# Adding bilinear corners on the vector engine instead of inside the transposes, tile by tile

### What is the reference?

```python
out = v00 * (1 - wx_) * (1 - wy_) + v01 * wx_ * (1 - wy_) + v10 * (1 - wx_) * wy_ + v11 * wx_ * wy_
return jnp.moveaxis(out, 1, -1)
...
sampled = bilinear_sample(feature_map, sampling_points)
keys = jnp.einsum('bnpc,dc->bnpd', sampled, W_k)
values = jnp.einsum('bnpc,dc->bnpd', sampled, W_v)
```

### Which lines change?

Two small tuples name tiles by their number in the pair. In the tiles 0, 2, 3, 4, 6 and 7, VectorE adds all four corners after the multiply (one add of 512 elements a partition, then one of 256, for each half), and TensorE transposes one plane, four transposes to a tile. In the tiles 5, 8, 11 and 12, VectorE does the first of the two adds, and TensorE accumulates two planes, eight transposes to a tile. The other six tiles (1, 9, 10, 13, 14 and 15) are as before. The adds work in place in `wbuf`, and each waits for the instruction before it through a semaphore of VectorE's own (`link`); other streams of VectorE may be issued in between.

```diff
+ALL_ADDED = (0, 2, 3, 4, 6, 7)
+ROWS_FIRST = (5, 8, 11, 12)
...
             def sample_T(i, g, gated):
 
+                corners = 1 if g in ALL_ADDED else 2 if g in ROWS_FIRST else 4
+
...
-                        for k in range(4):
+                        for k in range(corners):
                             last = mm(st[:, (2 * h + q) * 128:(2 * h + q + 1) * 128],
                                       wbuf[h][:, k, 2 * q:2 * q + 2, :].rearrange("p s c -> p (s c)"), id_sb[:, :],
                                       is_transpose=True, start=(h == 0 and q == 0 and k == 0),
-                                      stop=(h == 1 and q == 1 and k == 3), skip_group_check=True)
+                                      stop=(h == 1 and q == 1 and k == corners - 1), skip_group_check=True)
                     last.then_inc(sT_filled, 1)
...
-                    tt(wbuf[h][:, :, :, :].rearrange("p k s c -> p s k c"),
-                       G[:, pts, :].rearrange("p s (k c) -> p s k c", c=C),
-                       wg.unsqueeze(3).to_broadcast([128, PT // 2, 4, C]), ALU.mult).then_inc(weighed, 1)
+                    ins = tt(wbuf[h][:, :, :, :].rearrange("p k s c -> p s k c"),
+                             G[:, pts, :].rearrange("p s (k c) -> p s k c", c=C),
+                             wg.unsqueeze(3).to_broadcast([128, PT // 2, 4, C]), ALU.mult)
+                    if t in ROWS_FIRST or t in ALL_ADDED:
+                        yield from link(ins)
+                        ins = tt(wbuf[h][:, 0:2, :, :], wbuf[h][:, 0:2, :, :], wbuf[h][:, 2:4, :, :], ALU.add)
+                    if t in ALL_ADDED:
+                        yield from link(ins)
+                        ins = tt(wbuf[h][:, 0, :, :], wbuf[h][:, 0, :, :], wbuf[h][:, 1, :, :], ALU.add)
+                    ins.then_inc(weighed, 1)
                     yield
```

### Where does the old version spend its time?

One profiled execution on the slowest core, in us unless ns is written; L12 is line 12 of the kernel. 1 busy time (PEld: TensorE's weight loads), 2 busy tenths in 40 slices (PEclk: granted clock), 3 DMA queues, 4 the chain that ended last, 5 costly groups with the idle time before them and its releaser, 6 DMA issues.

```text
span 4029.7 us, 99415 instructions
## 1 busy us (share of the span) xinstructions
PE 3502.9 (87%) x37664; PEld 2987.6 (74%) x37664; DVE 2700.2 (67%) x4544; ACT 2246.6 (56%) x5233; POOL 2176.1 (54%) x2052
## 2 busy tenths in 40 slices
PE   3567989899898999989899998989989898998887
PEld 2456878777787877778787777877777787787776
DVE  1257686767767686776768677686767768677753
ACT  1234656566555665656565565656656565665554
POOL 0377665555655465565655556555555556557500
PEclk9977999999999999999999999999999999999998
DMA  5785738466473746648384664837557383743200
GB/s 184 231 280 155 245 101 262 132 199 200 138 240 100 246 148 190 213 122 254 101 249 143 189 214 121 255 99 238 157 181 216 115 263 103 234 137 89 74 4 6
DMA packets 680765, 687.76 MB, mean 171 GB/s; under 512 B 75530, under 2 KB 598078, under 8 KB 663742
## 3 DMA queue, kind: packets, MB, share of 16 engines
q1 hardware_dynamic: 581950, 412.22, 33.4%
q0 software_dynamic: 98304, 268.57, 21.9%
HBM read 405.90 MB, written 274.73 MB: 169 GB/s over the span
## 4 chain that ended last, share of the span: by engine, by line
PE 59%; DVE 20%; ACT 9%; issue 7%; POOL 2%; DMA 1%; SPq 1%; ACTq 0%; DVEq 0%; POOLq 0%
PE st L453 12%; PE yb L614 10%; PE hb L599 9%; PE xa L385 5%; DVE wbuf L1063 4%; PE kv L468 4%; DVE kv_sb L1063 4%; PE cb L510 3%; PE xa L407 3%; ACT hid L927 3%; PE st L385 2%; POOL gath L359 2%; PE cb L497 2%; PE cb L566 2%; PE cb L385 2%
## 5 line engine op out<-in xcount | busy, mean ns | idle before, releaser
L359 POOL DMA_INDIRECT gath<-corner_map,idx x2048 | 2175.9, 1062 | 1635.4 <-DVE wbuf L1063 712.6
L1063 DVE TENSOR_TENSOR wbuf<-gath,w 128x1024 f32<-128x1024 f32 x512 | 613.2, 1222 | 246.2 <-PE st L453 178.2
L927 ACT ACTIVATE hid<-hb 128x512 f32<-128x512 f32 x1024 | 554.4, 593 | 311.9 <-PE hb L599 306.6
L614 PE MATMUL yb<-hid,w 128*64 128x128 f32 x8192 | 597.5, 291 | 113.9 <-ACT hid L927 95.2
L453 PE MATMUL st<-id_sb,wbuf 128*128 128x128 f32 x4096 | 570.1, 299 | 76.3 <-issue 36.9
L614 PEld LDWEIGHTS yb<-hid,w 128*64 128x64 f32 x8192 | 467.6, 143 | 210.1 <-ACT hid L927 147.1
L599 PE MATMUL hb<-xgT,w 64*128 64x128 f32 x8192 | 618.2, 288 | 0.0
L599 PEld LDWEIGHTS hb<-xgT,w 64*128 64x128 f32 x8192 | 519.7, 191 | 103.9 <-issue 99.7
L453 PEld LDWEIGHTS st<-id_sb,wbuf 128*128 128x128 f32 x4096 | 511.9, 155 | 104.8 <-issue 77.8
L385 PE MATMUL xa<-id_sb,img 128*128 128x128 f32 x2048 | 350.2, 298 | 141.3 <-ACT rows L713 80.2
L713 ACT ACTIVATE sampT<-st 128x512 f32<-128x512 f32 x256 | 152.9, 597 | 553.0 <-PE st L453 550.8
(11 more groups left out here) (188 smaller groups left out, 4352.1 us busy)
## 6 DMA issues: line engine op xcount, KB each, us to landing
corner_map<-rows SPq DMA_DIRECT2D x224, 1024.0 KB
img<-x_dram SPq DMA_DIRECT2D x128, 1024.0 KB
gath<-corner_map,idx POOLq DMA_INDIRECT x2048
corner_map<-rows SPq DMA_DIRECT2D x32, 960.0 KB
out_dram<-outb SPq DMA_DIRECT2D x32, 256.0 KB, 3.0
interp_sb<-interp_dram SPq DMA_DIRECT2D x1, 1024.0 KB
w<-w_dram SPq DMA_DIRECT2D x1, 512.0 KB
w<-w_dram SPq DMA_DIRECT2D x2, 252.0 KB
```

Of the source, the lines that this page charges most:

```text
L359: pool.indirect_dma_start(gath[s][:, p, :], None, corner_maps[par].rearrange("y x c -> (y x) c"), bass.IndirectOffsetOnAxis(idx[par][:, g, ...
L614: last = mm(yb[a * C:(a + 1) * C, 0:128], w2[:, e * C:(e + 1) * C], hid[a][:, n, :], start=(h == 0 and n == 0), stop=(h == 1 and n == 3))
L927: nc.scalar.activation(hid[a][:, :, :].rearrange("p n f -> p (n f)"), hb[a][:, :], ACT.Relu).then_inc(h_relu, 1)
L1063: return V.tensor_tensor(out_, a, b, op)
```

### How long did it take before?

| what | value |
|---|---|
| time, median of 3 | 4031.87 us (4019.63 to 4037.24) |
| profiled execution: its time / its span | 4031.52 us / 4029.7 us |
| TensorE matmul busy (PE) | 3502.9 us, 87% |
| TensorE weight loads busy (PEld) | 2987.6 us, 74% |
| VectorE busy (DVE) | 2700.2 us, 67% |
| ScalarE busy (ACT) | 2246.6 us, 56% |
| GpSimd busy (POOL) | 2176.1 us, 54% |
| mean granted TensorE clock | 0.943 |

### What happened to the run time?

The edit hardly moved the run time (+0.45%).

The changed kernel takes 4044.7 us (median of 19 runs, 4033.7 to 4057.43) against 4028.39 us (19 runs, 4018.49 to 4039.27): the ratio is 1.0045, with a 95% interval from 1.0032 to 1.0057. The kernel is slower by about 18 us. The forecast was 3945 us, from 3870 to 4040.

The account below looks back on a forecast made before the run. TensorE was taken to bound most of the kernel (59% of the chain): 4032 - 196 us of transposes + 80 us of adds = 3916 us, and 30 us given back for lost slack made 3945 us, range 3870 to 4040.

Parts of the forecast that it names:

- the 30 us given back for lost slack: Whole kernel: both engines lose slack and meet more often, VectorE above all around the softmax averages; 30 us added.
- 85% of 231 us of transposes counts, 196 us: TensorE's sampling: 1664 removed transposes save about 231 us; by their 85% share on the chain, 196 us counts.
- 26% of the adds count, 80 us: VectorE's adds, 303 us over 16 pairs: 26% lies on the chain, like the multiply beside them, costing about 80 us.
- Tiles 0 to 7 get everything: Six changed tiles there gain fully: VectorE has 6 us free a step against 2.2 us of adds; 8, 11, 12 little.
- The rival: Where VectorE is full, adds stretch steps: 150 us on the path, 92 us saved, 4090 us; slower given 0.14.

### Why was the prediction wrong?

**Main cause.** VectorE's adds cost about as much as the transposes save. With the transposes taken out and no adds the kernel took 3888.8 us, 131 us under the 4020.3 us of the kernel before measured beside it; with the adds as well it took 4016.1 us, 127 us more. (These two kernels had 32 idle transposes of TensorE put ahead of the loop, which does away with the side effect named next.) What makes the change slower and not equal is a side effect: taking instructions out of TensorE's code ahead of its loop moved the head of the loop to a place where TensorE stops a second time in each round. That costs 24 us, the difference between the changed kernel (ratio 1.0045) and the same one with the 32 idle transposes (0.9986); 48 idle transposes put ahead of the loop of the kernel before brought the same stop there, and 31 us. So the forecast of 87 us less had the saving too large by 65 us and the adds too small by 47, and left out the 24 us; the 30 us given back for lost slack cover part of this.

Where the adds cost is read from the steps, a step being the time from the first sampling transpose of one tile to that of the next. With both kernels shifted, the adds make a pair 8.3 us longer, and 7.6 of these lie in three steps of 16: 1.7 us in that of tile 1, 3.1 in that of tile 5 and 2.8 in that of tile 11. About half is waiting: TensorE's wait grew by 1.07 us in the first and 2.37 us in the second, and the third is 0.71 us longer at full clock. The other half, an estimate by what is left, is half clock, whose time in a pair rises from 28 to 38 us.

- *TensorE bounds most of the kernel, so 85% of 231 us of transposes counts, 196 us.* The mechanism held, the term was too large: 131 us by itself. The price of 0.139 us was busy time divided by count, which holds transposes at half clock and the tail of each tile's last one. At full clock 16 take 1.97 us and 8 take 1.09 us, 0.11 us each, and the steps of tiles 8 and 12 became 0.88 us shorter with eight fewer; so 1664 are worth 183 us, and 85% of that is 156 us. I count the rest to waits that now end the steps (the step of tile 11 gained nothing from its eight fewer transposes, 13.89 us with and without them) and to half clock (22 us a pair before, 28 with the fewer transposes); how much each takes was not separated.
- *26% of the adds count, 80 us, as for the multiply beside them.* This is the step that failed. An average share of the chain does not carry over to new work put in particular steps. Added alone, with all transposes kept, the adds cost 91 us, with the shorter transposes 127 us, and the cost is uneven. In most steps it is zero: with and without adds, the steps of tiles 3 and 7 last 15.0 and 10.8 us. In the step of tile 5 the whole length of the adds arrives: they stand ahead of the attention's normalisation, which goes from VectorE over ScalarE back to TensorE, and TensorE's wait grew from 3.33 to 5.71 us. In the step of tile 1 about half of it does: the wait for VectorE's `qs` grew from 1.02 to 2.08 us.
- *Tiles 0 to 7 get everything, since VectorE has 6 us free in a step.* Wrong for the same reason. Free time summed over a step says nothing of a place in the order where everything waits for VectorE; two of the three bad steps are in that half, while the step of tile 7 took the adds without a trace. (The prediction counts six changed tiles there; with tile 5 they are seven.) Put in seven tiles only, and left out of 2, 6 and 12, the change was faster, ratio 0.9916; in the tiles 2, 6 and 12 alone it was slower, 1.0066.
- *The rival: adds that stretch steps one for one where VectorE is full, 4090 us.* Its mechanism was right for VectorE's tight places, though it looked for them in the later tiles, and its time was too slow: it let 92 us of the saving count, and 131 did. The place of the code in memory was in neither account.
- *The clock was not in the sum.* Its mean in the middle of the run fell from 0.95 to 0.92, 195 us more at half clock in 3200 us. Part of this comes with the removed transposes, for without any adds the same stretch has 92 us more. The rest goes with the adds, and where it is seen to begin it begins behind a wait of TensorE: in the step of tile 11 a wait of 1.00 us was followed in some rounds by full clock and 14.6 us, in others by half clock and 17.4 us. A wait of TensorE can cost more than its length.

The adds that delay VectorE's query stream (`os_`, for which TensorE waits) in the step of tile 11 are those of tile 11 itself, by the traces: they stand in VectorE's order between the `mx` reduction and that stream. From the start of the one to the end of the other VectorE takes 14.37 us in each of 13 rounds without adds, and also with adds in the tiles 2, 6 and 12 alone; with adds in tile 11 it takes 15.07, 0.70 us more, as the step does at full clock. A kernel without the adds of tile 11 alone was not run.

### What carries over to other kernels?

Before moving work to an engine with free time, look step by step for where another engine waits for a later instruction of that engine's order; in such a step the added work is paid in part or in full, and TensorE's clock can add to it; in the others it may cost nothing. Price removed work by the distance of its instructions at full clock, not by busy time over count. When a change alters the number of instructions ahead of a loop, compare the first microseconds of a round in both traces, for the place of the loop's head alone was worth 0.6 per cent here, about 24 us.

### What did the runs show of the hardware?

TensorE stops whenever its loop jumps back, in these traces for 2.8 to 3.6 us and in three rounds of the changed kernel for 4.5 to 5.0 us, and may stop again, for 1.8 to 3.2 us, a few instructions later. The second stop came and went with nothing but 32 or 48 idle transposes ahead of the loop: +31 us on the kernel before (4020.3 to 4051.1 us), -24 us on the changed one. The instruction queue moves 16 KB at a time (5.37 MB in 328 packets in the changed kernel), and such a fetch overlaps all 24 second stops of the two kernels that have them. The Trainium skill's page "Runtime: NRT & Kernel Launch", section "Instruction fetch mechanics", says that instructions come in blocks of 256 which are fetched ahead in sequence, mostly hidden, and that a taken branch to code outside the blocks at hand costs a fetch before the engine goes on. The stop at the jump (3.0 us) agrees. These runs add that a second fetch can stay unhidden behind the jump. The likely reason is that the jump then lands near a block's end: the change takes 416 instructions out ahead of the loop, 48 transposes put 96 in, the two differ by 512, which is two such blocks, and both show the second stop. No trace shows where a block ends, so this is an inference.

A wait of TensorE of 1.00 us was followed by half clock in one pair and not in another of the same run, and the step then took 17.4 instead of 14.6 us. In the step of tile 11 this happened in 22 of the 39 traced rounds of three kernels with this wait, and in none of the 26 of two kernels whose wait there is 0.65 or 0.67 us; their other work differs too, so these rows give no limit. The Trainium skill's page "TensorE: Matmul & The Clock Gate", section "HAM oscillation — how this bites in real kernels", tells of waits for DMA after which each tile starts with a cold clock. These rows agree in that the half clock begins behind the wait, with 2.8 us as the price of one; here the wait is for VectorE, and not every round pays.
